# Delta rule of a two-layer kernel: LayerNorm moments ahead of the batch loop, beta folded into the inverted triangle, and the solve and the scan as TensorE loops over staged weights

**Profiler page.** One profiled execution on the slowest core, in us unless ns is written; L12 is line 12 of the kernel. 1 busy time (PEld: TensorE's weight loads), 2 busy tenths in 40 slices (PEclk: granted clock), 3 DMA queues, 4 the chain that ended last, 5 costly groups with the idle time before them and its releaser, 6 DMA issues. The chain is left out here.

```text
span 2491.1 us, 55427 instructions
## 1 busy us (share of the span) xinstructions
PE 1942.5 (78%) x18566; PEld 850.4 (34%) x18566; DVE 1705.4 (68%) x3077; ACT 1193.1 (48%) x2281; POOL 1125.1 (45%) x651
## 2 busy tenths in 40 slices
PE   4523554454999999658599779999999999999984
PEld 1212444320222222346344313333333333333333
DVE  5652311785777777364366468888888888888857
ACT  2320000012667777302166536666666666666654
POOL 3630001440000000263200148888888888888877
PEclk8757955565889999769799969999999999999995
DMA  1112000153111110411388732322222222223201
GB/s 37 16 20 36 4 4 4 42 156 86 35 36 38 38 38 25 126 50 48 93 277 285 247 81 76 80 70 69 68 68 77 76 69 68 68 69 80 73 6 43
DMA packets 239759, 179.76 MB, mean 72 GB/s; under 512 B 59636, under 2 KB 226676, under 8 KB 239236
## 3 DMA queue, kind: packets, MB, share of 16 engines
q1 hardware_dynamic: 228036, 172.31, 24.8%
q0 software_dynamic: 2304, 4.74, 0.6%
q10 hardware_dynamic: 9280, 0.79, 0.3%
HBM read 101.16 MB, written 75.26 MB: 71 GB/s over the span
## 5 line engine op out<-in xcount | busy, mean ns | idle before, releaser
L857 DVE TENSOR_REDUCE maxima_l<-max_l 128x1 f32<-128x512 f32 x1024 | 673.8, 685 | 119.4 <-PE max_l L933 108.8
L897 ACT ACTIVATE probs_l<-exp_l 128x512 f32<-128x512 f32 x1024 | 580.1, 599 | 320.7 <-PE exp_l L946 308.7
L830 POOL TENSOR_TENSOR part_sums_l<-probs_l 128x1024 f32<-128x1024 f32 x256 | 624.2, 2438 | 162.9 <-ACT probs_l L897 152.5
L933 PE MATMUL max_l<-k_stack_l,q_stack_l 96*128 96x512 f16 x1024 | 401.5, 392 | 42.5 <-DMA k_stack_l<-scratch_qk_l 25.5
L946 PE MATMUL exp_l<-q_stack_l,k_stack_l 100*128 100x512 f16 x1024 | 388.7, 382 | 0.0
L1140 DVE TENSOR_REDUCE maxima_l<-max_l 128x2 f32<-128x1024 f32 x256 | 305.8, 1222 | 93.0 <-PE max_l L1224 91.8
L1176 ACT ACTIVATE probs_l<-exp_l 128x512 f32<-128x512 f32 x512 | 282.8, 598 | 124.0 <-PE exp_l L1238 123.1
L981 PE MATMUL pv_bank_l<-probs_l,v_ring_l 128*32 128x512 f32 x2048 | 273.7, 606 | 0.3 <-issue 0.3
L933 PEld LDWEIGHTS max_l<-k_stack_l,q_stack_l 96*128 96x128 f16 x1024 | 99.0, 97 | 429.1 <-DVE maxima_l L857 382.9
L1578 POOL IOTA rows_e<- 128x32 int32 x1 | 0.2, 189 | 450.3 <-POOLq L26 450.3
L836 POOL TENSOR_TENSOR part_sums_l<-part_sums_l 128x512 f32<-128x512 f32 x128 | 183.2, 1431 | 10.0
(11 more groups left out here) (267 smaller groups left out, 2733.2 us busy)
## 6 DMA issues: line engine op xcount, KB each, us to landing
scratch_qk_l<-parts_g SPq DMA_DIRECT2D x128, 256.0 KB, 2.2
q_stack_l<-scratch_qk_l SPq DMA_DIRECT2D x192, 128.0 KB, 2.7
k_stack_l<-scratch_qk_l SPq DMA_DIRECT2D x192, 128.0 KB, 2.8
scratch_v_l<-v_g SPq DMA_DIRECT2D x32, 512.0 KB, 3.6
v_ring_l<-scratch_v_l SPq DMA_DIRECT2D x64, 256.0 KB, 3.0
scratch_stack_l<-parts_c SPq DMA_DIRECT2D x96, 128.0 KB, 2.3
q_stack_l<-scratch_stack_l SPq DMA_DIRECT2D x64, 96.0 KB, 2.1
k_stack_l<-scratch_stack_l SPq DMA_DIRECT2D x64, 96.0 KB, 2.1
```

The lines of the kernel that those rows point to most:

```text
L830: pool.tensor_tensor(part_sums[:, i, h, :, :], probs[:, i, h, 0:2, :], probs[:, i, h, 2:4, :], ALU.add).then_inc(pair_sum.sem, 1)
L857: dve.reduce_max(maxima[:, s % 2, at % NT, at // NT:at // NT + 1], max_ps[at % 2][:, :], AX).then_inc(max_taken.sem, 1)
L897: act.activation(probs[:, i, at // NT, at % NT, :], exp_ps[exp_bank(s, at)][:, :], ACT.Exp, scale=a.scale).then_inc(prob_tile.sem, 1)
L933: pe.matmul(max_ps[at % 2][:, :], qs[0:SHIFT_ROW, s % RING, h, k * P:(k + 1) * P], ks[0:SHIFT_ROW, s % RING, h, :], start=True, stop=True) ...
```

**Old kernel.**

| stretch of the profiled execution (its time 2492.9 us, span 2491.1 us) | us from the span's start |
| --- | --- |
| setup, x loaded; first moments begin | 0 to 15.0 |
| front, 8 batches; last `a_mat` begins | 15.0 to 158.07 |
| storing and loading the diagonal blocks, inversion, `invT` loads issued | 158 to 216.7 |
| solve: first `y` product begins | 220.14 |
| scan: first `err` begins | 308.91 |
| scan ends, last output copy begins | 422.00 |
| output projection of the delta rule, then all the rest | 423 to 2491.1 |

**Computes.**

```
def _delta_rule(q, k, v, beta):
    def step(S, inp):
        q_t, k_t, v_t, b_t = inp
        pred = jnp.einsum('bhk,bhkv->bhv', k_t, S)
        err = (v_t - pred) * b_t[..., None]
        S = S + jnp.einsum('bhk,bhv->bhkv', k_t, err)
        o_t = jnp.einsum('bhk,bhkv->bhv', q_t, S)
        return (S, o_t)
    ...
q = _l2norm(split(x @ Wq, Dk))
k = _l2norm(split(x @ Wk, Dk))
v = split(x @ Wv, Dv)
beta = jax.nn.sigmoid(x @ Wbeta).transpose(0, 2, 1)
o = _delta_rule(q, k, v, beta)
...
x = x + _L0_attn_ref(_layernorm(x, axis=-1), ...)
x = x + _L0_ffn_ref(_layernorm(x, axis=-1), ...)
x = x + _L1_attn_ref(_layernorm(x, axis=-1), ...)
x = x + _L1_ffn_ref(_layernorm(x, axis=-1), ...)
```

**Modification.** The setup stage is gone: its constants are built inside the front, x comes in eight loads with a semaphore each, and the moments of LayerNorm are taken in three groups of batches ahead of the loop. The two products with beta on GpSimd are dropped; the solve multiplies the inverted triangle by beta instead (`weighted`). The mask of q k^T moves from VectorE to GpSimd. In the front the orders of the engines are rearranged: the products k k^T of a batch now come one turn after its projections (before, they came two turns after the transpose of its input, with ScalarE's copy of them one more turn later). In the solve and the scan GpSimd copies what TensorE reads into fixed, double-buffered tiles, and TensorE's code is a first pass written out and then a loop.

```diff
 def delta_front(nc, g, ins, scratch):
...
         def _(pool):
-            def weight(b):
-                pool.tensor_tensor(beta_mask[:, b % 2, :, :], over_chunks(g.lower), bc(g.beta[:, b, :], DA), ALU.mult).then_inc(mask_ready.sem, 1)
-                pool.tensor_tensor(g.rhs[:, b, :, 0:DA], v[:, :, :], bc(g.beta[:, b, :], DA), ALU.mult).then_inc(bv_ready.sem, 1)
-            def weight_k(b):
-                pool.tensor_tensor(g.rhs[:, b, :, DA:2 * DA], g.k[:, b, :, :], bc(g.beta[:, b, :], DA), ALU.mult).then_inc(bk_ready.sem, 1)
+            def mask_keys(b):
+                pool.wait_ge(gram_sb.sem, gram_sb.made(b, 0))
+                pool.tensor_tensor(g.qk[:, b, :, :], gram[:, b % 2, :, 1, :], over_chunks(upper), ALU.mult).then_inc(qk_ready.sem, 1)
...
         def _(dve):
-            for i in range(B + 3):
+            take_moments(0)
+            take_moments(1)
+            centre(0)
...
+            dve.memset(g.cross[:, :, :, :], 0.0).then_inc(zeroed, 1)
+            centre(1)
+            take_moments(2)
+            for i in range(B + 2):
                 if i < B:
-                    take_moments(i)
-                if 2 <= i < B + 2:
-                    normalise(i - 2)
+                    to_tokens(i)
+                if i == 0:
+                    centre(2)
+                if i >= 2:
+                    mask(i - 2)
                 if i < B:
-                    centre(i)
+                    squares_and_beta(i)
                 if 1 <= i <= B:
-                    to_tokens(i - 1)
-                if i >= 3:
-                    mask(i - 3)
+                    normalise(i - 1)
...
         def _(act):
-            for i in range(B + 3):
+            for i in range(B + 1):
+                if i + 1 < B:
+                    centre(i + 1)
+                    transposed(i + 1)
                 if i < B:
-                    centre(i)
-                    transposed(i)
-                if 1 <= i <= B:
-                    tokens(i - 1)
-                if i >= 3:
-                    grams(i - 3)
+                    tokens(i)
+                if i >= 1:
+                    grams(i - 1)
...
         def _(pe):
-            for i in range(B + 2):
+            for i in range(B + 1):
+                if i + 1 < B:
+                    transpose(i + 1)
                 if i < B:
                     project(i)
-                if i >= 2:
-                    grams(i - 2)
+                if i >= 1:
+                    grams(i - 1)
...
 def delta_solve(nc, g):
...
+            def solve(pair, first):
+                for e, i in UNITS:
+                    if i == 0:
+                        wait_ge(pe, rhs_staged.sem, rhs_staged.made(pair, e), g.passed)
+                        wait_ge(pe, weighted_ready.sem, weighted_ready.made(pair, e), g.passed)
+                    if not first:
+                        wait_ge(pe, solved.sem, solved.made(pair - 1, 2 * e + i), g.passed)
+                    chunks(y_bank, e, i, weighted, lambda rows, c: rhs[rows, e, c, :], y_ps)
+                for e, i in UNITS:
+                    if i == 0:
+                        wait_ge(pe, cross_staged.sem, cross_staged.made(pair, e), g.passed)
+                    wait_ge(pe, y_sb.sem, y_sb.made(pair, 2 * e + i), g.passed)
+                    chunks(z_bank, e, i, cross, lambda rows, c: y[rows, e, c, :], z_ps)
+                for e, i in UNITS:
+                    wait_ge(pe, z_sb.sem, z_sb.made(pair, 2 * e + i), g.passed)
+                    chunks(y_bank, e, i, weighted, lambda rows, c: z[rows, e, c, :], tz_ps)
+
+            solve(0, True)
+            with pe.Fori(1, B // 2) as pair:
+                solve(pair, False)
+
+        @block.gpsimd
+        def _(pool):
+            def weigh(pair, e):
...
+                pool.tensor_tensor(weighted[:, e, :, :], g.invT[:, b, :, :], bc(g.beta[:, b, :], DA), ALU.mult).then_inc(weighted_ready.sem, 1)
...
 def delta_scan(nc, g):
...
+            def grown(c, s, first=False):
+                wait_ge(pe, err_ready.sem, err_ready.made(c, 0), g.passed)
+                heads(grow_bank[s], lambda rows, b: k_stage[rows, s, b, :], err[:, s, :, :], always, always).then_inc(grow_ps.sem, 1)
+                heads(o_bank[s], lambda rows, b: qk_stage[rows, s, b, :], err[:, s, :, :], lambda b: first and b == 0,
+                      last_batch).then_inc(o_ps.sem, 1)
...
+            grown(0, 0, True)
+            pe.wait_ge(staged.sem, staged.made(1, 0))
+            read(1, 1, False)
+            grown(1, 1)
+            with pe.Fori(1, CH // 2) as pair:
+                for s in range(2):
+                    c = pair * 2 + s
+                    wait_ge(pe, staged.sem, staged.made(c, 0), g.passed)
+                    read(c, s, True)
+                    grown(c, s)
+
+        @block.gpsimd
+        def _(pool):
             for c in range(CH):
                 s = c % 2
...
+                if c >= 2:
+                    pool.wait_ge(o_ps.sem, o_ps.made(c - 2, 0))
+                pool.tensor_copy(kqT_stage[:, s, :, :, :], g.kqT[:, :, c, :, :])
+                pool.tensor_copy(k_stage[:, s, :, :], g.rhs[:, :, c, DA:2 * DA])
+                pool.tensor_copy(qk_stage[:, s, :, :], g.qk[:, :, c, :]).then_inc(staged.sem, 1)
```

More of the change, by code:

```diff
@@ L90 @@
 RMS_EPS = 1e-5
[L93 to L129, removed]
+NORM_GROUPS = ((0, 1), (1, 4), (4, B))
 def over_chunks(mask):
@@ L144, in delta_front @@
         pb = lambda name, *shape: ctx.enter_context(nc.psum_tensor(name + "_ps_a", [P, *shape], F32))
-        xT_bank, k_bank, q_bank, v_bank, beta_bank, gram_bank = pb("xT", N), pb("k", N), pb("q", N), pb("v", N), pb("beta", N), pb("gram", 2, N)
+        xT_bank, gram_bank = [pb(f"xT{i}", N) for i in range(2)], pb("gram", 2, N)
+        q_bank, k_bank, v_bank, beta_bank = pb("q", N), pb("k", N), pb("v", N), pb("beta", N)
         w, w_beta, w_rep = sb("w_a", [P, 3, D]), sb("w_beta", [P, HA]), sb("w_rep", [P, HA, DA])
-        stats, mv = sb("stats_a", [P, 2, NT, 6]), sb("mv_a", [P, 2, NT, 2])
-        var_eps, rstd, shift = sb("var_eps_a", [P, 2, NT]), sb("rstd_a", [P, 2, NT]), sb("shift_a", [P, 2, NT])
+        stats, mv = sb("stats_a", [P, T, 6]), sb("mv_a", [P, T, 2])
+        var_eps, rstd, shift = sb("var_eps_a", [P, T]), sb("rstd_a", [P, T]), sb("shift_a", [P, T])
         xn, xnT = sb("xn_a", [P, 2, NT, D]), sb("xnT_a", [P, 2, N])
-        raw, squares = sb("raw", [P, 2, 2, CH, DA]), sb("squares", [P, 2, CH, DA])
+        raw, squares, qn = sb("raw", [P, 2, 2, CH, DA]), sb("squares", [P, 2, CH, DA]), sb("qn", [P, CH, DA])
         norm2, inv_norm = sb("norm2", [P, 2, 2, CH]), sb("inv_norm", [P, 2, 2, CH])
[L152 to L156, removed]
+        beta_rows, beta_mask = sb("beta_rows", [P, CH, DA]), sb("beta_mask", [P, 2, CH, DA])
+        gram, a_mat = sb("gram", [P, 2, CH, 2, DA]), sb("a_mat", [P, 2, CH, DA])
+        lower, upper = sb("lower", [P, DA]), sb("upper", [P, DA])
+        own, w_loaded, w_ready, built, zeroed = sem("own"), sem("w_a_loaded"), sem("w_ready"), sem("built"), sem("zeroed")
+        x_loaded = [sem(f"x_loaded{b}") for b in range(B)]
         made = lambda name, per=1: Product(sem(name), per)
@@ L166, in delta_front @@
         a_stored, a_loaded = [sem(f"a_stored{i}") for i in range(2)], sem("a_loaded")
+        group_of = lambda b: [n for n, (first, end) in enumerate(NORM_GROUPS) if first <= b < end][0]
+        N_BUILT = 5 + 2 * HA
         block = ctx.enter_context(nc.Block())
@@ L170, in _ @@
         def _(sp):
-            for n, name in enumerate(("L0_attn_Wq", "L0_attn_Wk", "L0_attn_Wv")):
-                sp.dma_start(w[:, n, :], ins[name]).then_inc(w_loaded, 16)
-            sp.dma_start(w_beta[:, :], ins["L0_attn_Wbeta"]).then_inc(w_loaded, 16)
+            for b in range(B):
+                sp.dma_start(g.x[:, b * NT:(b + 1) * NT, :], ins["L0_attn_x"].rearrange("b (k p) d -> b p k d", p=P)[b]).then_inc(x_loaded[b], 16)
             def store(b):
@@ new lines, in _ @@
+            pool.affine_select(out=g.ident[:, :], in_=g.ident[:, :], compare_op=ALU.not_equal, fill=1.0,
+                               base=0, pattern=[[-1, P]], channel_multiplier=1).then_inc(built, 1)
+            for h in range(HA):
+                rows = slice(h * DA, (h + 1) * DA)
+                pool.wait_ge(built, 5 + 2 * h)
+                pool.affine_select(out=lower[rows, :], in_=lower[rows, :], compare_op=ALU.is_gt, fill=0.0,
+                                   base=0, pattern=[[-1, DA]], channel_multiplier=1).then_inc(built, 1)
+                pool.wait_ge(built, 6 + 2 * h)
+                pool.affine_select(out=upper[rows, :], in_=upper[rows, :], compare_op=ALU.is_ge, fill=0.0,
+                                   base=0, pattern=[[1, DA]], channel_multiplier=-1).then_inc(built, 1)
@@ new lines, in _ @@
+            pool.wait_ge(built, N_BUILT)
+            for n, (first, end) in enumerate(NORM_GROUPS):
+                tiles = slice(first * NT, end * NT)
```

(154 more changed lines are left out.)

125 lines of the change are left out of this document (47 added, 78 removed).

**Estimate beforehand.** The prediction took the scan and solve to be bound by the arrival of TensorE's code, not data or arithmetic. Scan 41 plus solve 15 minus front 7 gave 49 us saved: 2443 us, between 2420 and 2468.

**Outcome.** Faster: a run takes 1.7% less time than it did.

The changed kernel takes 2448.01 us (median of 4 runs, 2444.19 to 2453.43), the kernel before 2491.34 us (median of 4 runs); the ratio is 0.9832 with a 95% interval of 0.9817 to 0.9848. Its profiled execution has a span of 2444.7 us, 46.4 us less than before.

| stretch | before, us | after, us | difference |
| --- | --- | --- | --- |
| start to first product of the inversion (front) | 170.57 | 169.00 | -1.6 |
| inversion to first product of the solve | 49.57 | 51.70 | +2.1 |
| solve, to the first `err` | 88.77 | 74.17 | -14.6 |
| scan, to the last output copy | 113.09 | 62.33 | -50.8 |
| everything up to the first product of the last attention | 1023.53 | 1019.31 | -4.2 |

What follows compares the result with a forecast made beforehand.

Steps and rivals of the forecast that it cites:

- The main cause: Scan and solve: bound by the arrival of TensorE's code, which a loop does not load again; 41 and 15 us saved.
- The solve: Solve stage, 89 us before: first passes, staging, looped pairs and a tail of 3 sum to 73, 15 saved.
- The two first passes: Solve, pairs 0 and 1: code arriving for the first time, 6 packets each, 17 and 21 us.
- the two passes of loaded code: Solve, pairs 2 and 3: 12 groups of 1.1 us and a bubble, 14 us each.
- the 4 us of staging: Solve: staging ahead of the first passes of pairs 0 and 1, 4 us.
- The scan: Scan stage, 113 us before: first passes plus 12 chunks run from memory sum to 72 us, 41 saved.
- The first four chunks: Scan, chunks 0 to 3: first passes, 7 packets of code plus GpSimd's first staging, about 24 us.
- the other twelve: Scan, later chunks from memory: four groups of 64 matmuls at 0.86 us, and waits, about 4.0 us each, against 7.4.
- The front: Front stage: starts earlier, but its new order is a closed ring; ends about 7 us later.
- closed ring: Front: grams, ACT's copies and next xn, PE's transposes and projections, DVE's work, normalise; 19.5 us a batch against 16.6.
- The last attention: Attention after the scan: no saving or loss entered in the sum of 49 us saved.
- the later loop: Later attention loop: 10 packets in 900 us on the instruction queue, taken to show that a loop is not loaded again.

**Why the prediction was right, and in which steps not.**

The forecast was 2443 us with a range of 2420 to 2468; 2448.0 us was measured. That the total is so close is in part luck: the scan and the front came out 10 and 9 us better than forecast, and the last attention, which was to stay as it was, took 22.5 us more.

**The main cause, right.** The forecast said that the solve and the scan wait for TensorE's code, and that a loop is loaded once. In the two stages together the kernel now takes 136.5 us where it took 201.9: 65.4 us saved, more than the whole gain. The queue of code brings 19 packets there instead of 54, and the gaps of 1.5 to 2.1 us after every 128 matmuls stand only in the first passes. With the two loops written out and all else kept, the stages took 216.2 us and the kernel 2541.2, of which 9.7 are waits added to keep the later code in its place. So the loops are the cause; the staged tiles are only what makes them possible, and cost some us by themselves.

By the Trainium skill, page "Runtime: NRT & Kernel Launch", section "Instruction fetch mechanics", code comes in blocks of 16 KiB, 256 instructions, crossing from one to the next is mostly hidden, and kernels prefer full unrolling where possible. The size agrees with the trace (0.88 MB in 54 packets, and a stop after every 128 matmuls with their 128 weight loads). The other two do not hold here: with instructions as short as these (64 matmuls in 0.6 to 0.9 us), a new block costs a stop of 1.5 to 2.1 us, and the unrolled form loses 79.7 us in the two stages.

**The solve, right in the sum, less so in its terms.** 73 us were forecast, 74.2 measured from the first product on. The two first passes were put at 17 and 21 us and took 21.4 and 25.3. That was made up by the two passes of loaded code, put at 14 each, of which the first took 13.3 and both together 25, and by the 4 us of staging, which stand ahead of the first product (that stretch grew by 2.1 us).

**The scan, mis-sized.** The forecast gave a chunk in the loop 4.0 us, from groups of 64 at 0.86 us as they ran before. They ran so at 1.2 GHz. Without gaps the granted clock is 0.98 of full, a new group starts every 0.60 us and a chunk takes 3.0. The first four chunks took 25.5 us where 24 were forecast, the other twelve 36.8 and not 48. The scan took 62.3 us and not 72: 10 us better.

**The front, mechanism right, size wrong.** The forecast saw the new order as a closed ring of 19.5 us a batch against 16.6 before; the trace has 18.6 to 20.1 in the first five turns. Part of that agreement is luck: the products k k^T, put at 2.0 us as they ran before at full clock, took 3.6 us at a granted clock of 0.50, behind 5.5 us of idleness; against that, TensorE's transposes began 0.6 us after the start of ScalarE's normalising of the input, which had been counted in full with 1.65. That it is this ring was shown by putting the projections ahead of the transposes on TensorE: a turn fell to 13.7 us and the kernel to 2418.9. But the forecast let the front end 7 us later, and it ended 1.6 earlier. The first `kqT` was there at 32.6 us, where it came at 39.7 before, and the next five turns took 96.9 us against 82.0: with these alone the front would have ended 7.8 us later. But the ring is closed only while there is a next input to normalise: the last two turns took 12.6 and 9.3 us, 21.9 together, where they took 30.8 before. So the work taken from GpSimd and VectorE and the early start gained next to nothing in the front, because its order put ScalarE's copies into the path of every projection.

**The last attention, missed.** The forecast took the later loop as proof that loops stay loaded, and everything behind the delta rule as unchanged. The loop kept its code and lost its place. Its body has 1634 instructions, 6.38 packets' worth. Counted through TensorE's program in packets of 256, it lay from 87.06 to 93.44 before, over 7 packets, and lies from 51.68 to 58.07 now, over 8, since the code ahead of it got shorter. In this place it is loaded again at each of its turns: 57 packets in 800 us where there were 6, 9 in a full turn, and TensorE stops for 2.8 us at each of six jumps back. The work behind it loses 3.5 to 4.7 us at each jump. The stage takes 1011.8 us where it took 989.4: 22.5 us of the gain are given back. Three kernels show that the place is the cause: moved by 152 instructions the changed kernel brings 5 packets there, the attention takes 990.1 us and the kernel 2427.5; moved by a whole packet of 256 it brings 57 and the attention takes 1017.6; and the kernel before, moved by 152, brings 57 as well and becomes 31 us slower, 5 of them by the padding. The kernels with the loops written out and with the projections put first, whose attention lies over 8 packets too, also bring 57 and take 1015.3 and 1015.5 us there.

The solve's own loop is a check on the count. It has 1566 instructions and lies from 14.95 to 21.07, over 8 packets if the count begins with the program, and yet it is not loaded again (19 packets for both stages). But the first stops of the solve show where the edges are: the changed kernel's come after 365 and 491 matmuls, at 11.77 and 12.76 by the count, and that of the kernel before after 238, at 10.77. So all of TensorE's code lies some 0.23 packets further on than the count says. The solve's loop then lies over 7, from 15.18 to 21.30, and all attention bodies keep the number given above.

By the same section of that page of the Trainium skill TensorE has room for 2048 instructions, which is 8 blocks, and a taken branch whose target is not in the current window of two pages forces a fetch. A window of two does not hold here: over 7 packets the body jumps back six times while 5 or 6 packets come in 800 us. A body over 8 that is lost and one over 7 that stays agree with a store of 8 blocks in which the next one is already on its way, but that is an argument: the runs show the 7 and the 8, not the store. The attention over 8 packets takes from 1011.8 to 1018.0 us from kernel to kernel; the difference lies at the jumps, which add 23.0 to 28.7 us in all, while TensorE's own stops stay at 17 to 18. Why the work behind loses more than the stop, and not the same everywhere, is open. The 4.2 us saved between the scan and the last attention are no larger than the scatter of that stretch among the changed kernel and its four variants (1016.9 to 1025.3 us).

Sum of the trace: -1.6 + 2.1 - 14.6 - 50.8 - 4.2 + 22.5 + 0.1 = -46.5 us, against 46.4 by the two spans.

**What to carry to other kernels.**

Where an engine stands in "issue" at regular distances, compare its packets of code with its instructions: long runs of very short instructions are bound by the arrival of their code, and a loop pays, even with copies into fixed tiles to make its addresses constant. After any change to the length of a program look at the code packets of every later loop near the limit; here 152 instructions of padding in the right place, useless in themselves, are worth some 20 us. Taking work off engines brings nothing while one ring through all of them sets the turn: follow the order on each engine first.

**What the runs showed of the hardware that was not expected.**

- A loop of 1634 instructions on TensorE stays loaded over 7 packets of 256 and is loaded anew at every turn over 8: 9 packets a turn, a stop of 2.8 us on TensorE at each jump back, and 3.8 to 4.8 us of the stage's time for each. The loops of the solve (1566 instructions) and the scan (1037) stayed loaded: 19 packets for both stages.
- The stops for code stand at packet edges, at full packets plus 0.77 by the count through the program in both kernels. So how far TensorE gets before its first stop depends on the place: after some 64 us of idleness it ran 238 matmuls of the solve and their weight loads in the kernel before, and 365 in the changed one.
- 152 instructions that only hold waits already met cost TensorE about 17 us (155.8 to 173.07), and 256 of them let the next stage begin 11.35 us later still (184.42): 0.11 us each. As padding they are free only where that much idle time is left.
- The gaps cost twice: with them the granted clock was 0.50 in the scan, without them 0.98, and the same 64 matmuls took 0.86 and 0.60 us.
